# The feed-forward layernorm of a local-attention layer: weight and deviation in one operation from PSUM to PSUM, the shift added from PSUM

### What does this kernel compute?

```python
def ffn_layer(x, g, bln, W1, b1, W2, b2):
    mu = x.mean(-1, keepdims=True)
    var = ((x - mu) ** 2).mean(-1, keepdims=True)
    xn = (x - mu) / jnp.sqrt(var + 1e-05) * g + bln
    hg = xn @ W1 + b1
    a, gate = jnp.split(hg, 2, -1)
    return a * jax.nn.gelu(gate, approximate=False) @ W2 + b2
...
for i in range(DEPTH):                      # DEPTH = 6
    x = attn_layer(shift_tokens(x), Wqkv[i], q_scale[i], k_scale[i], Wo[i]) + x
    x = ffn_layer(shift_tokens(x), ln_g[i], ln_b[i], W1[i], b1[i], W2[i], b2[i]) + x
```

### What does the change do?

The multiplication by the layernorm's weight no longer runs as an operation of its own between the square and the variance matmul. One operation multiplies the centred values, which stay in PSUM, by the weight and by the inverse deviation, and writes the product into another quarter of the same PSUM bank; the shift is then added from there into SBUF. The variance matmul writes into that quarter, too, and waits for the square alone.

```diff
@@ TensorE @@
             def variance(f):
-                e.wait_ge(f_xg, f + 1)
-                e.matmul(PS[:, B_FFN, 0:HALF], MEAN, c2[:, :], start=True, stop=True).then_inc(f_var, 1)
+                e.wait_ge(f_sq, f + 1)
+                e.matmul(PS[:, B_FFN, HALF:2 * HALF], MEAN, c2[:, :], start=True, stop=True).then_inc(f_var, 1)
@@ ScalarE @@
             def deviation(f):
                 e.wait_ge(f_var, f + 1)
-                e.activation(rstd[:, :], PS[:, B_FFN, 0:HALF], ACT.Ln, bias=KC[:, 2:3]).then_inc(f_ln, 1)
+                e.activation(rstd[:, :], PS[:, B_FFN, HALF:2 * HALF], ACT.Ln, bias=KC[:, 2:3]).then_inc(f_ln, 1)
@@ VectorE @@
-            def gains(f):
-                l = f // 2
-                e.wait_ge(f_sq, f + 1)
-                e.tensor_scalar(xg[:, :], PS[:, B_FFN, 0:HALF], CO[:, l * NV + C_G:l * NV + C_G + 1], None,
-                                ALU.mult).then_inc(f_xg, 1)
             def normed(f):
                 l = f // 2
                 e.wait_ge(f_rs, f + 1)
-                e.tensor_tensor(xg[:, :], xg[:, :], rstd[:, :], ALU.mult).then_inc(f_n, 1)
+                scaled = PS[:, B_FFN, HALF:2 * HALF]
+                e.scalar_tensor_tensor(out=scaled, in0=PS[:, B_FFN, 0:HALF],
+                                       scalar=CO[:, l * NV + C_G:l * NV + C_G + 1], in1=rstd[:, :],
+                                       op0=ALU.mult, op1=ALU.mult).then_inc(f_n, 1)
                 e.wait_ge(f_n, f + 1)
-                e.tensor_scalar(hl[:, :], xg[:, :], CO[:, l * NV + C_B:l * NV + C_B + 1], None,
+                e.tensor_scalar(hl[:, :], scaled, CO[:, l * NV + C_B:l * NV + C_B + 1], None,
                                 ALU.add).then_inc(f_h, 1)
...
-                (quantize, 7, 3), (sums, 4, 1), (gains, 1, -1), (quantize, 7, 4), (keys, 4, 2),
+                (quantize, 7, 3), (sums, 4, 1), (quantize, 7, 4), (keys, 4, 2),
```

More of the change, by code:

```diff
@@ L111, in build @@
         rstd = sb("rstd", [P, HALF])
-        xg = sb("xg", [P, HALF])
         hl = sb("hl", [P, HALF])
@@ L216, in build @@
         f_sq = sem("f_sq")
-        f_xg = sem("f_xg")
         f_var = sem("f_var")
```

### What does the profiler show before the change?

One profiled execution on the slowest core, in us unless ns is written; L12 is line 12 of the kernel. 1 busy time (PEld: TensorE's weight loads), 2 busy tenths in 40 slices (PEclk: granted clock), 3 DMA queues, 4 the chain that ended last, 5 costly groups with the idle time before them and its releaser, 6 DMA issues. The chain is left out here.

```text
span 462.6 us, 18460 instructions; the slowest of 8 cores (454.7 to 462.6 us)
## 1 busy us (share of the span) xinstructions
PE 399.3 (86%) x7636; PEld 324.1 (70%) x7636; DVE 328.9 (71%) x867; ACT 315.5 (68%) x959; POOL 220.8 (48%) x235
## 2 busy tenths in 40 slices
PE   7889887899998989898989898989897886786886
PEld 6677656677776868676868686868686775564675
DVE  2689986567674676667676767766676849999396
ACT  2388632678886688878888888887888854564250
POOL 4053342676573648484848484846462102443010
PEclk9999998899996999999999999999999999999999
DMA  6991006000051002400140024000000000000000
GB/s 162 319 311 62 0 1 183 3 5 3 3 183 51 3 3 79 155 4 4 55 179 4 3 73 161 4 3 5 4 3 3 3 0 2 0 1 1 1 1 13
DMA packets 10479, 23.72 MB, mean 51 GB/s; under 512 B 1086, under 2 KB 8476, under 8 KB 9628
## 3 DMA queue, kind: packets, MB, share of 16 engines
q1 hardware_dynamic: 10396, 22.54, 15.5%
HBM read 22.40 MB, written 0.13 MB: 49 GB/s over the span
## 5 line engine op out<-in xcount | busy, mean ns | idle before, releaser
L678 ACT ACTIVATE SH<-PS,nb,rq 128x64 f32<-128x64 f32 x192 | 75.1, 396 | 18.6 <-DVE nb L804 18.4
L936 POOL TENSOR_TENSOR qk<-t,rt 128x512 f32<-128x512 f32 x48 | 61.1, 1273 | 36.5 <-DVE t L778 34.9
L927 POOL TENSOR_TENSOR rt<-rt,LT 128x512 f32<-128x512 f32 x48 | 61.0, 1272 | 28.7 <-DVE rt L768 28.5
L458 PE MATMUL PS<-XS,WL 128*128 128x128 f32 x384 | 57.0, 294 | 3.8 <-issue 2.0
L458 PEld LDWEIGHTS PS<-XS,WL 128*128 128x128 f32 x384 | 49.0, 200 | 10.8 <-issue 8.0
L944 POOL TENSOR_TENSOR SH<-SH,rs 128x256 f32<-128x256 f32 x48 | 29.4, 612 | 54.0 <-DVE rs L813 54.0
L1013 PE MATMUL PS<-kT,qz 128*128 128x256 f32 x128 | 32.6, 391 | 12.9 <-DVE SH L1168 7.1
L789 DVE TENSOR_SCALAR rq<-rn 128x4 f32<-128x4 f32 x48 | 11.2, 234 | 39.3 <-ACT rn L666 39.3
L490 PE MATMUL PS<-sq,MAT 128*128 128x256 f32 x96 | 32.0, 416 | 6.6 <-ACT sq L644 6.0
L678 ACT ACTIVATION_READ_ACCUMULATOR SH<-PS,nb,rq 128x1 f32 x192 | 37.3, 194 | 0.0
L644 ACT ACTIVATE sq<-PS 128x512 f32<-128x512 f32 x48 | 28.6, 595 | 11.0 <-DVE rt L768 10.5
(11 more groups left out here) (192 smaller groups left out, 964.4 us busy)
## 6 DMA issues: line engine op xcount, KB each, us to landing
WL<-in_wl SPq DMA_DIRECT2D x6, 2048.0 KB, 9.9
WB<-in_w SPq DMA_DIRECT2D x8, 512.0 KB, 8.4
W<-in_f SPq DMA_DIRECT2D x6, 341.0 KB
WM<-in_wmod SPq DMA_DIRECT2D x2, 384.0 KB, 7.0
W<-in_f SPq DMA_DIRECT2D x6, 128.0 KB
TAB<-in_tabs SPq DMA_DIRECT2D x1, 512.0 KB, 7.1
WG<-in_wgu SPq DMA_DIRECT2D x2, 128.0 KB, 5.4
W<-in_f SPq DMA_DIRECT2D x6, 42.5 KB
```

What stands on the lines that cost most here:

```text
L458: m = e.matmul(PS[:, n % 2, i * HALF:(i + 1) * HALF], WL[:, l % 2, w:w + P], x, start=True, stop=True)
L678: x = e.activation(pe_[:, p, u * DH:(u + 1) * DH], PS[:, B_SCORE, u * DH:(u + 1) * DH], ACT.Exp, bias=nb[:, p, u:u + 1], scale=rq[:, n % 4 ...
L927: e.tensor_tensor(x, x, table, ALU.mult).then_inc(s_t2, 1)
L936: e.tensor_tensor(qk[:, p, :], t1[:, p, :], rt[:, p, :], ALU.add).then_inc(s_add, 1)
```

### How long did it take before?

| what | value |
|---|---|
| time, median of 3 runs | 464.25 us (460.36 to 498.72) |
| the profiled execution: its time | 464.41 us |
| the profiled execution: span of the slowest core | 462.6 us (cores 454.7 to 462.6) |
| granted TensorE clock, by core | 0.978 to 0.996 of full speed |
| busy, PE / PEld / DVE / ACT / POOL | 399.3 / 324.1 / 328.9 / 315.5 / 220.8 us |

### What was expected?

The feed-forward pass was taken as a serial chain that every engine's list waits on in twelve rounds. About 0.5 us a round, some 6 us in all: 464.25 less 6.4 is 457.8 us, with 453 to 462 us 8 times in 10.

### Faster or slower?

Change in run time: -1.5%.

| what | before | after |
|---|---|---|
| time, median | 461.88 us (6 runs) | 455.15 us (6 runs, 453.93 to 456.07) |
| ratio of the times | | 0.985, 95% interval 0.981 to 0.989 |
| the profiled execution: its time | 464.41 us | 454.29 us |
| the profiled execution: span, slowest core | 462.6 us | 452.2 us |
| the profiled execution: span, quickest core | 454.7 us | 445.9 us |

The kernel is 6.7 us faster, 1.5%. The ratio leaves out one disturbed run of before, which took 498.72 us; the medians are of all runs.

A forecast was written before the change was run, and what follows sets the result against it.

The forecast's parts named there:

- The clash over SBUF: Layernorm scaling: GpSimd's multiplication stretches the first operation to 1330 ns; two PSUM operations of 0.35 us save some 0.9 us.
- Nothing for the weight's own operation: Weight's multiplication before the variance matmul: its 0.35 us leaves a place where VectorE had slack, so no gain counted.
- Only about 0.5 us of a round arrives, since ScalarE's order holds: Feed-forward pass: of 0.9 us, only ScalarE's idle time before Gelu can go, 5.3 us in eleven rounds, 0.48 a round.

### Why was the prediction right?

The prediction gave 457.8 us and a gain of 6.4 us; measured were 455.15 us and 6.7 us. Of the 2.7 us between the two times, 2.4 us are the time before: the forecast started from 464.25 us, the median of three runs, and the median of six is 461.88 us. The main cause of the outcome is that the layernorm's scaling no longer waits for a GpSimd multiplication that runs beside it in SBUF: with that multiplication cut short the kernel before takes 454.86 us against 461.31 us without the cut, and with the product in PSUM, but all three operations and waits kept, 455.31 us.

**The clash over SBUF: right.** The prediction read the long runs of the deviation's product (1.33 us against 0.28) as a clash with GpSimd, and priced the new operations at 0.35 us each; they take 0.358 and 0.351 us. It left open the rounds in which that product was short. There the shift was held instead, for 1.17 us, so eleven of the twelve passes clashed, and the two operations of a pass, summed over the passes of an undisturbed core, fell by 9.1 us (17.6 to 8.5).

**Nothing for the weight's own operation: right in the times.** The prediction counted nothing for taking it out. With it put back, in PSUM, the kernel takes 455.31 us against 455.15 us without. The traces allow up to 0.7 us on a core, in three of the eleven intervals between passes. In the last one, 0.17 us longer with the operation, the variance matmul waits for it (TensorE idle for 1.03 us, against 0.64 us for the square alone). In the other two a VectorE operation that comes ahead of that round's weight operation starts about 0.3 us later; why is open. One of the two, from the start of one Gelu table load to the next on core 3, takes 22.31 us with the operation and 22.09 us in the changed kernel (243.16 to 265.25 us):

```profile
247.13 1.28 ACT L713 ACT_TABLE_LOAD   x1
...
269.44 1.28 ACT L713 ACT_TABLE_LOAD   x1
```

**Only about 0.5 us of a round arrives, since ScalarE's order holds: mis-sized.** This is the step that was off. Its sum was loose, too: 0.5 us in twelve rounds is 6.0 us, and the idle time that it names is 5.3 us, but it took off 6.4 us. The starts of the Gelu table load on core 3, before and after, bound two rounds each:

```profile
225.23 1.28 ACT L714 ACT_TABLE_LOAD   x1
...
247.76 1.28 ACT L714 ACT_TABLE_LOAD   x1
...
270.96 1.28 ACT L714 ACT_TABLE_LOAD   x1
```

```profile
221.19 1.28 ACT L712 ACT_TABLE_LOAD   x1
...
243.16 1.28 ACT L712 ACT_TABLE_LOAD   x1
...
265.25 1.28 ACT L712 ACT_TABLE_LOAD   x1
```

The rounds went from 22.53 to 21.97 us and from 23.20 to 22.09 us in these two; over all eleven intervals of this core the fall is 8.5 us (249.0 to 240.5), 0.77 a round. The first of the two comes near the forecast: ScalarE's idle time before Gelu goes, so that Gelu starts 0.49 us earlier, counted from the table load, and the round is 0.56 us shorter. But there, too, the next eviction waits for TensorE before and after, and comes 0.68 us earlier:

```profile
227.77 0.88 ACT L724 ACTIVATE ga<-PS,CO 128x128 f32<-128x128 f32 x3 [0.37 <-PE PS L573]
...
232.92 0.39 ACT L697 ACTIVATE ot<-PS 128x256 f32<-128x256 f32 x1 [0.38 <-PE PS L535]
```

```profile
223.24 0.87 ACT L722 ACTIVATE ga<-PS,CO 128x128 f32<-128x128 f32 x3
...
228.20 0.39 ACT L695 ACTIVATE ot<-PS 128x256 f32<-128x256 f32 x1 [0.19 <-PE PS L533]
```

In the second more arrives. The same core's timeline from its Gelu to the eviction of the next values, before and after:

```profile
250.50 0.88 ACT L724 ACTIVATE ga<-PS,CO 128x128 f32<-128x128 f32 x3 [0.57 <-PE PS L573]
...
253.87 1.13 PE L458 MATMUL PS<-XS,WL 128*128 128x128 f32 x8 [0.41 <-issue]
...
254.93 0.78 PE L535 MATMUL PS<-lpt,lv 32*64 32x64 f32 x40
...
255.78 0.39 ACT L697 ACTIVATE ot<-PS 128x256 f32<-128x256 f32 x1 [0.51 <-PE PS L535]
```

```profile
245.21 0.87 ACT L722 ACTIVATE ga<-PS,CO 128x128 f32<-128x128 f32 x3
...
248.39 1.13 PE L456 MATMUL PS<-XS,WL 128*128 128x128 f32 x8 [0.41 <-issue]
...
249.45 0.78 PE L533 MATMUL PS<-lpt,lv 32*64 32x64 f32 x40
...
250.30 0.38 ACT L695 ACTIVATE ot<-PS 128x256 f32<-128x256 f32 x1 [0.33 <-PE PS L533]
```

Counted from the table loads at 247.76 and 243.16 us, Gelu comes 0.69 us earlier, the next projection and the values matmuls 0.88 us, and the eviction 0.88 us. The eviction waits for TensorE, before and after, so ScalarE is not what holds this round: TensorE's list is, from the gate matmuls through the down matmul and the projection to the values, and it takes over the full 0.9 us. The other 0.2 us of this round's 1.11 us are those of the same interval above, which is 22.31 us long with the weight's operation put back. The prediction followed ScalarE's list past Gelu and took it for the only one that reaches the next round. No run took ScalarE's share apart; this is read from the two traces.

**From rounds to the time: left out.** The gain in the rounds would have given more than 6.7 us. In the runs whose cores are listed, the quickest core went from 453.6 to 455.2 us (seven runs of before) to 445.2 to 447.1 us (six runs of the changed kernel), the slowest core from 458.0 to 461.0 us to 451.8 to 454.0 us: by the medians 8.7 us less on the quickest, 6.4 us less on the slowest, which sets the time. So two misses, a round mis-sized at 0.5 us and a slowest core that gains less, nearly cancel; that the gain came out so close to 6.4 us is partly luck. What sets the slowest core apart is seen on core 1 of the changed kernel, around 270 us (windows: busy us of each engine with its instructions, granted clock, DMA share, GB/s):

```profile
270.00:272.00 2.00, 1.08 (x9) 0.57 (x8) 1.69 (x5) 1.98 (x5) 1.27 (x1) 1.00 0.94 389
272.00:274.00 2.00, 0.26 (x29) 0.26 (x28) 0.00 (x0) 1.06 (x5) 0.00 (x0) 1.00 0.23 90
274.00:276.00 2.00, 2.00 (x30) 1.73 (x20) 0.89 (x4) 1.75 (x6) 0.00 (x0) 0.73 0.09 20
276.00:278.00 2.00, 2.00 (x12) 1.77 (x16) 0.34 (x3) 0.02 (x1) 0.00 (x0) 0.50 0.71 221
```

```profile
273.74 0.42 PE L493 MATMUL PS<-MAT,sq 128*32 128x1 f32 x29 [2.66 <-issue]
```

While the next layer's weights come in at 389 GB/s, TensorE stops in the middle of a group of matmuls and stands for 2.66 us, waiting for nothing that the profile shows; after that the granted clock is 0.50, its lower level of 1.2 GHz, for some 3 us. That round takes 25.7 us on core 1 and 22.1 us on core 3, which has no such stop. In the profiled execution of before, three cores stop for 1.2 us or more at that place near 140 us and none near 273 us; of the changed kernel, one and three; with GpSimd's multiplication cut short, two and one in the kernel before and four and none in the changed one. Single executions show that, so whether the shorter rounds bring the stops about was not settled, nor what TensorE waits for.

### What carries over to other kernels?

An operation that takes 0.29 us in some rounds and 1.3 us in others, at one shape, may well be a clash and not a cost: look for an operation of another engine that ends just before it does, and move one operand out of the memory that both use. Shorten the other engine's operation in an otherwise unchanged kernel to prove it. To see how much arrives, follow every engine's list from the change to the next round, and look at the undisturbed cores: the slowest core's time mixes the gain with stops, whose cause these runs leave open.

### What did the runs show of the hardware?

- VectorE's SBUF to SBUF operations of 128x128 floats take 0.28 to 0.30 us alone and, beside a GpSimd multiplication in SBUF, until 0.08 to 0.15 us after that one's end. It is a wait for the end: in the run with the product alone back in SBUF the shift took 0.87 to 0.99 us on core 3, ended 0.08 us after GpSimd too, and with GpSimd's operation cut to 0.25 us the product took 0.33 us at most.
- An operation with one operand in PSUM and one in SBUF is not held, whether it writes to PSUM (0.358 us) or to SBUF (0.35 us). PSUM costs the shift 0.065 us against an undisturbed SBUF source (0.351 against 0.286 us), and the plain product nearly nothing (0.300 against 0.29 us).
- Where VectorE's product from SBUF to SBUF started 0.02 us before GpSimd's operation, GpSimd's took 1.40 us in place of 1.27. With the product in PSUM and the same order (223.92 against 223.94 us) it took 1.26 us.
